# A two-layer interaction tower: field rotations by DMA, a new order of the chunk pipeline, split products as single 512-column instructions

## The edit

It rewrites the loop. Fields are laid out in groups of 16 partitions, so that rotating `x` by 16, 32 and 48 partitions gives the other pairs; six SyncE transfers a chunk make these rotations, and the shuffles go. The second layer takes four `whole` products (three of them one 1536-column instruction) and twelve split ones, in four groups of three; products, casts and subtractions stay single 512-column instructions with a signal each, while the buffers are taken and given back by groups of three. In TensorE's order the last group of a chunk stands in the next iteration, ahead of the first layer's products. The bias of layer 1 becomes a row of `p16`; the direct half is rectified and added in one VectorE instruction. The three parts are made for half a tile at a time, in place in `land`, and the sums over components are taken per tile.

The core of the diff (new constants, loading, weights and the dense layers are left out):

```diff
+            def rotate(c, parity):
+                sp.wait_ge(s_x, 2 * c + 2)
+                for a in range(1, XS):
+                    turn = a * TURN
+                    sp.dma_start(xr[0:P - turn, parity, a, :], xr[turn:P, parity, 0, :]).then_inc(s_rot, 16)
+                    sp.dma_start(xr[P - turn:P, parity, a, :], xr[0:turn, parity, 0, :]).then_inc(s_rot, 16)
...
+            def low_part(c, k):
+                n = c * GROUPS + k
+                for a in range(WIDE):
+                    pool.wait_ge(s_high, n * WIDE + a + 1)
+                    nc.gpsimd.tensor_tensor(low[:, k, a, :], raw[:, k, a, :], high[:, k, a, :].bitcast(F32), ALU.subtract)\
+                      .then_inc(s_low, 1)
...
+                for f in range(min(g, GATHERS_IN) * FIELDS // GATHERS_IN, min(g + 1, GATHERS_IN) * FIELDS // GATHERS_IN):
+                    gather(f)
...
+            def use_split(of, k, last=False):
...
+                for a in range(WIDE):
+                    pe.wait_ge(s_high, n * WIDE + a + 1)
+                    nc.tensor.matmul(psum, w2h[:, j * WIDE + a, :], high[:, k, a, :], start=False, stop=False)
+                    nc.tensor.matmul(psum, w2l[:, j * WIDE + a, :], high[:, k, a, :], start=False, stop=False)
+                for a in range(WIDE):
+                    pe.wait_ge(s_low, n * WIDE + a + 1)
+                    done = nc.tensor.matmul(psum, w2h[:, j * WIDE + a, :], low[:, k, a, :], start=False,
+                                            stop=last and a == WIDE - 1)
+                done.then_inc(s_sused, 1)
+
+            if live(c):
+                pe.wait_ge(s_w123, c + 1)
...
+                for j in range(1, YS):
+                    nc.tensor.matmul(sum2, w2w[:, j, :], whole[:, W1_3 + j - 1, :], start=(j == 1), stop=False)
+            if live(c + 1):
+                if live(c):
+                    pe.wait_ge(s_raw, c * SPLITS + 3)
+                make_y(1, 1)
+            if live(c - 1):
+                use_split(c - 1, GROUPS - 1, last=True)
+            if live(c + 1):
+                use_l1(0)
+                if live(c):
+                    pe.wait_ge(s_raw, c * SPLITS + 6)
+                make_y(1, 2)
+                if live(c):
+                    pe.wait_ge(s_raw, c * SPLITS + 9)
+                make_y(1, 3)
+                pe.wait_ge(s_p16, c + 2)
+                nc.tensor.matmul(misc[:, :], w16[:, :], p16[:, :], start=False, stop=False)
+                use_l1(1)
+                use_l1(2)
+                use_l1(3)
+            if live(c):
+                use_split(c, 0)
...
+                    pe.wait_ge(s_x, 2 * c + 4)
+                    pe.wait_ge(s_z1, c + 2)
...
+            if live(c):
+                use_split(c, 1)
...
+                use_split(c, 2)
...
+            def high_part(of, k):
+                n = of * GROUPS + k
+                if past(n - (GROUPS - 1)):
+                    act.wait_ge(s_sused, n - (GROUPS - 1))
+                for a in range(WIDE):
+                    act.wait_ge(s_raw, n * WIDE + a + 1)
+                    nc.scalar.copy(high[:, k, a, :], raw[:, k, a, :]).then_inc(s_high, 1)
...
+                act.wait_ge(s_l1sum, c * YS + 2 * YS)
+                for half in range(2):
+                    nc.scalar.activation(xr[half * HID:(half + 1) * HID, (g + 1) % 2, 0, :], misc[0:HID, :], ACT.Relu)\
+                      .then_inc(s_x, 1)
...
+            def make_split(of, k):
...
+                if past(n - (GROUPS - 1)):
+                    dve.wait_ge(s_low, n * WIDE - (GROUPS - 1) * WIDE)
+                for a in range(WIDE):
+                    nc.vector.tensor_tensor(raw[:, k, a, :], ytile(j, at), xr[:, at, 1 + a, :], ALU.mult).then_inc(s_raw, 1)
...
+            if live(c - 1):
+                make_split(c - 1, GROUPS - 1)
+            if live(c):
+                dve.wait_ge(s_x, 2 * c + 2)
+                nc.vector.tensor_tensor(whole[:, W1_3:W1_3 + WIDE, :], ybank[:, 1:YS, :], thrice(xr[:, parity, 0, :]),
+                                        ALU.mult).then_inc(s_w123, 1)
...
+            if live(c + 1):
+                dve.wait_ge(s_b, c + 2)
+                make_l1(0)
...
+            if live(c):
+                dve.wait_ge(s_rot, (c + 1) * ROT_DONE)
+                for k in range(GROUPS - 1):
+                    make_split(c, k)
+            if live(c + 1):
+                dve.wait_ge(s_high16, 2 * c + 4)
+                nc.vector.tensor_tensor(p16[at_low, :], raw16, p16[at_high, :].bitcast(F32), ALU.subtract).then_inc(s_p16, 1)
+                for j in range(1, YS):
+                    dve.wait_ge(s_y, (c + 1) * YS + 1 + j)
+                    make_l1(j)
...
-                def shuffle(a):
-                    nc.vector.stream_shuffle(xr[:, parity, a, :], xr[:, parity, 0, :],
-                                             [(i + a) % FIELDS for i in range(FIELDS)]).then_inc(s_shuf, 1)
```

More of the change, by code:

```diff
@@ L51, with live, past @@
 YS, XS = 4, 4
[L52 to L68, removed]
+TURN = 16
+Y_TURN = (((0, 7), (0, 6), (1, 5), (1, 15)), ((1, 8), (0, 12), (0, 15), (1, 3)),
[3 rows of a table added]
+B_TURN = ((0, 6), (1, 3), (0, 15), (1, 0), (0, 12), (1, 13), (0, 0), (1, 14))
+EXTRAS = 24
+EXTRA_Y, EXTRA_B = slice(0, EXTRAS), slice(32, 32 + EXTRAS)
+WIDE = XS - 1
+GROUPS = 4
+SPLITS = YS * WIDE
+W1_3, W_L1, W_0 = 0, 3, 7
+WHOLE_SLOTS = 8
+ROT_DONE = 16 * 2 * WIDE
+HALF_D = D // 2
+FIRST_D = 2 * DD
+GATHERS_IN = 12
 MT1, MT2 = TOP1 // P, TOP2 // P
 HALF = 512
-def whole_summed1(c):
-    return YS if isinstance(c, int) and c == 0 else whole_before(c - 1) + (L1_AT + YS)
+def live(c):
+    return not isinstance(c, int) or 0 <= c < CHUNKS
+def past(value):
+    return not isinstance(value, int) or value > 0
 def mlp_steps():
@@ L107, in dlrm_tower @@
         land = sb("land", [P, FIELDS, D])
-        emb = sb("emb", [P, FIELDS, EMB_TILES * D])
+        land_top = land[:, :, :].rearrange("p f d -> p (f d)").bitcast(BF16)\
+            .rearrange("p (f d two) -> p f d two", f=FIELDS, two=2)
+        parts = sb("parts", [P, D, PARTS, FIELDS], BF16)
         ident = sb("ident", [P, P])
+        identb = sb("identb", [P, P], BF16)
         sel = sb("sel", [PARTS * FIELDS, YS + 1, P], BF16)
-        identb = sb("identb", [P, P], BF16)
         w1t = sb("w1t", [P, YS + 1, CIN])
-        w2t = sb("w2t", [P, YS * XS, CIN])
         w16 = sb("w16", [P, CIN], F32R)
-        bias1 = sb("bias1", [P, 1])
+        w2w = sb("w2w", [P, YS, CIN])
+        w2h = sb("w2h", [P, SPLITS, CIN], F32R)
+        w2l = sb("w2l", [P, SPLITS, CIN], F32R)
         bias2 = sb("bias2", [P, 1])
-        parts = sb("parts", [P, DD, PARTS, FIELDS], BF16)
-        rest = sb("rest", [P, DD, FIELDS])
         stack_raw = sb("stack_raw", [P, 2, N], BF16)
         stack = stack_raw[0:PARTS * FIELDS, :, :]
[L121 to L128, removed]
         at_again, at_low, at_high = slice(32, 64), slice(64, 96), slice(96, P)
@@ L154, in dlrm_tower, with thrice @@
         misc_b = misc[:, :].bitcast(BF16)
+        direct = slice(HID, P)
         def ytile(j, parity):
             return ybank[:, YS if j == 0 and parity else j, :]
+        def thrice(tile):
+            return tile.unsqueeze(1).to_broadcast([P, WIDE, N])
         s_idx = sem("s_idx")
@@ L223, in _ @@
             sp.dma_start(za[0:DENSE, :], dense).then_inc(s_top, 16)
[L225 to L230, removed]
+            def rotate(c, parity):
[4 more added lines that the diff above has]
+                    sp.dma_start(xr[P - turn:P, parity, a, :], xr[0:turn, parity, 0, :]).then_inc(s_rot, 16)
+            with sp.Fori(0, CHUNKS, 2) as c:
+                rotate(c, 0)
+                rotate(c + 1, 1)
             sp.wait_ge(s_act, 2 * (MT1 + MT2 + 1))
@@ L247, in low_parts @@
[L247 to L255, removed]
-                      .then_inc(s_low, 1)
@@ new lines, in iteration @@
+            def iteration(c, g, t=None):
+                if t is not None and g == 0:
+                    next_rows(t + 1)
+                for k in range(GROUPS):
+                    if t is not None and g == 0 and k == GROUPS - 1:
+                        pool.wait_ge(s_parts, 2 * t + 3)
+                    low_part(c, k)
+                if t is None:
+                    return
+                for f in range(min(g, GATHERS_IN) * FIELDS // GATHERS_IN, min(g + 1, GATHERS_IN) * FIELDS // GATHERS_IN):
@@ L300, in make_b @@
[L300 to L316, removed]
@@ new lines, in pe_iteration, with make_y, use_l1 @@
+        def pe_iteration(pe, c, g, t):
+            parity = g % 2
+            sum2 = acc2[:, parity, :]
+            def make_y(to, j):
+                nc.tensor.matmul(ytile(j, (g + to) % 2), sel[:, j, :], stack[:, (g + to) % 2, :],
+                                 start=True, stop=True).then_inc(s_y, 1)
+            def use_l1(j):
+                pe.wait_ge(s_l1, (c + 1) * YS + j + 1)
```

(245 more changed lines are left out.)

346 lines of the change are left out of this document (76 added, 270 removed), and 3 rows, old and new, of the table Y_TURN.

## The computation

```python
e = stack([tbl_f[ids[:, f]] for f in range(32)], axis=1)      # (1024, 32, 64)
def cin(h, h0, W, b):                                         # every pair (h, m), per d
    return relu(einsum('bhd,bmd,ohm->bod', h, h0, W.reshape(128, Hn, 32)) + b[None, :, None])
x1 = cin(e, e, W1, b1)                                        # (1024, 128, 64)
direct2 = cin(x1[:, :64], e, W2, b2)                          # (1024, 128, 64)
z = concatenate([x1[:, 64:], direct2], axis=1).sum(-1)        # (1024, 192)
h = concatenate([z, dense_ctx], axis=1)
y = relu(relu(h @ W_top1 + b_top1) @ W_top2 + b_top2) @ W_top3
```

## Baseline

| before | value |
| --- | --- |
| time, median of 3 | 2477.14 us (2476.98 to 2478.33) |
| the profiled execution: time, span of its profile | 2477.76 us, 2475.6 us |
| busy PE, DVE, ACT, POOL (share of the span) | 2289.5 us (92%), 2393.4 (97%), 1543.1 (62%), 2118.0 (86%) |
| chain that ended last | DVE 35%, PE 34%, issue 15%, POOL 11% |
| 1200 to 1219.5 us: busy PE, DVE, ACT, POOL | 18.25, 19.38, 12.71, 15.54 us |
| start of GpSimd's first subtraction (L254) | 62.20 us |
| 2440 to 2476 us: busy PE, DVE, POOL | 31.79, 10.99, 0.00 us |
| VectorE's subtraction of `p` (L556) | 1095 ns |
| load of `idx`, 128 KB, issue to landing | 2.4 us |

### One profiled run, no edit

How to read it: one execution, slowest core, us unless ns; L and a number is a source line. 1 busy time by engine, 2 the same in 40 slices (tenths; PEclk the granted TensorE clock), 3 DMA queues, 4 the chain that set the end, 5 groups by cost and what they waited for, 6 DMA issues and landing times.

```text
span 2475.6 us, 38091 instructions
## 1 busy us (share of the span) xinstructions
PE 2289.5 (92%) x7880; PEld 1320.3 (53%) x7880; DVE 2393.4 (97%) x4057; ACT 1543.1 (62%) x2705; POOL 2118.0 (86%) x1676
## 2 busy tenths in 40 slices
PE   1999999999999999999999999999999999999998
PEld 0555555555555555555555555555555555555553
DVE  3999999999999999999999999999999999999995
ACT  1666666666666666666666666666666666666662
POOL 5999988998899988999889998999988998787782
PEclk9999999999999999999999999999999999999999
DMA  2000000000000000000000000000000000000000
GB/s 67 5 4 5 21 0 5 4 4 21 2 4 5 4 20 3 4 4 5 19 3 5 4 4 19 4 4 5 21 1 5 4 4 21 0 0 0 0 0 0
DMA packets 40292, 19.29 MB, mean 8 GB/s; under 512 B 34801, under 2 KB 35441, under 8 KB 40114
## 3 DMA queue, kind: packets, MB, share of 16 engines
q0 software_dynamic: 8192, 8.40, 1.7%
q1 hardware_dynamic: 32050, 10.45, 1.7%
HBM read 11.49 MB, written 0.00 MB: 5 GB/s over the span
## 4 chain that ended last, share of the span: by engine, by line
DVE 35%; PE 34%; issue 15%; POOL 11%; DVEq 3%; ACT 2%; POOLq 0%; DMA 0%; ACTq 0%
DVE raw L564 14%; PE acc L308 10%; POOL low L254 9%; DVE whole L543 9%; DVE xr L613 5%; PE misc L308 5%; PE acc L322 4%; PE acc L325 4%; PE acc L323 4%; DVE parts L537 3%; PE ybank L297 2%; ACT high L446 2%; DVE z L572 1%; PE ybank L414 1%; POOL emb L238 1%
## 5 line engine op out<-in xcount | busy, mean ns | idle before, releaser
L254 POOL TENSOR_TENSOR low<-raw,high 128x512 fp32r<-128x512 f32 x1408 | 1871.9, 1357 | 243.5 <-ACT high L446 227.5
L446 ACT CAST high<-raw 128x512 fp32r<-128x512 f32 x1408 | 852.0, 618 | 503.9 <-DVE raw L564 498.5
L564 DVE TENSOR_TENSOR raw<-ybank,xr 128x512 f32<-128x512 f32 x1408 | 899.9, 675 | 4.4 <-ACT xr L459 4.4
L322 PE MATMUL acc<-high,w2h 128*128 128x512 f32 x1408 | 795.4, 565 | 0.0
L308 PE MATMUL acc<-whole,w2t 128*128 128x512 f32 x1280 | 599.9, 599 | 0.0
L325 PE MATMUL acc<-low,w2h 128*128 128x512 f32 x1408 | 554.7, 394 | 0.8 <-POOL low L254 0.8
L323 PE MATMUL acc<-high,w2l 128*128 128x512 f32 x1408 | 553.2, 393 | 0.0
L308 PE MATMUL misc<-whole,w1t 128*128 128x512 f32 x1024 | 523.4, 613 | 9.2 <-DVE whole L543 3.0
L543 DVE TENSOR_TENSOR whole<-ybank,xr 128x512 f32<-128x512 f32 x640 | 411.7, 674 | 0.0
L543 DVE TENSOR_TENSOR whole<-ybank,bsb 128x512 f32<-128x512 f32 x512 | 340.1, 685 | 8.0
L308 PEld LDWEIGHTS acc<-whole,w2t 128*128 128x128 f32 x1280 | 233.1, 190 | 195.6 <-issue 153.5
(11 more groups left out here) (50 smaller groups left out, 1302.3 us busy)
## 6 DMA issues: line engine op xcount, KB each, us to landing
emb<-land SPq DMA_DIRECT2D x7, 1024.0 KB, 5.4
land<-in_tbl,idxs POOLq DMA_INDIRECT x224, 2.4
w2t<-in_W SPq DMA_DIRECT2D x1, 1024.0 KB, 6.2
emb<-in_tbl,idxs POOLq DMA_INDIRECT x32, 2.4
wt<-in_W_top SPq DMA_DIRECT2D x1, 512.0 KB, 6.1
w1t<-in_W1a SPq DMA_DIRECT2D x1, 320.0 KB, 3.7
whole<-in_W1b SPq DMA_DIRECT2D x1, 256.0 KB, 4.6
wt<-in_W_top SPq DMA_DIRECT2D x1, 256.0 KB, 5.7
```

Source lines behind the costliest of these rows:

```text
L254: nc.gpsimd.tensor_tensor(low[:, i % PART_RING, :], raw[:, i % RAW_RING, :], high[:, i % PART_RING, :].bitcast(F32), ALU.subtract)\
L322: nc.tensor.matmul(psum, w2h[:, k, :], high[:, slot, :], start=False, stop=False)
L446: nc.scalar.copy(high[:, i % PART_RING, :], raw[:, i % RAW_RING, :]).then_inc(s_high, 1)
L564: nc.vector.tensor_tensor(raw[:, k % RAW_RING, :], y, x, ALU.mult).then_inc(s_raw, 1)
```

## Timing with the edit

The edit cost 35.0% of the run time.

The changed kernel takes 3343.68 us (3341.47 to 3348.05, 4 runs) against 2477.42 us, a ratio of 1.350 with a 95% interval of 1.348 to 1.352: 866 us slower, where 42 us faster was forecast.

The account below looks back on a forecast made before the run. GpSimd was to bound 84 chunks and the loop through `x` 44: 84 x 18.5 + 44 x 17.0 = 2302 us, plus start 82 and end about 50, 2434 us. Predicted 2435 us, 2365 to 2515 in 8 of 10 cases.

Parts of the forecast that it names:

- GpSimd's rate: GpSimd's pace in the chunk loop: twelve subtractions a chunk at 1.28 us each, 15.4 us, before gathers.
- the 84 chunks with gathers: Twelve chunks of sixteen over seven tiles: GpSimd's subtractions 15.4 us plus gathers about 3.1 us, 18.5 us a chunk.
- the loop through `x`: Rectifications, six transfer issues and their landing, products, the p16 difference, TensorE and signals: about 17.0 us a chunk.
- the other 44: The remaining chunks of the 128, taken to be bound by the loop through `x` at 17.0 us each.
- the start alone, 20 us: Before the first subtraction: a whole tile must be cut into parts first, moving it from 62 to 82 us.
- the end: After the chunk loop: with no half of the dense layers hidden, it costs about 50 us.
- 2.67 gathers at 1.26 us: GpSimd's gather share in twelve chunks of sixteen over seven tiles, put at about 3.1 us a chunk.
- 0.47 us an issue: In the loop through `x`: the time to issue each of the six SyncE transfers a chunk.
- The named way to the other side: GpSimd keeps 1.36 us beside busy VectorE, transfers land late: 84 x 19.4 + 44 x 17.6 + 132, 2536 us; slower 0.31.

## Afterwards

### Why the prediction was wrong

**The main cause, which the forecast did not have.** VectorE's subtraction of `p`, the low part of one row block of the first layer, reads two SBUF operands. The changed kernel lets GpSimd, right behind its gathers, run nine SBUF subtractions without a break, 11.1 us, and in 77 of 128 chunks this one VectorE instruction did not get in until the run was over: 8 to 12 us instead of 1.1, 732 us together. Everything that makes `x` stands behind it. With one of its operands read from PSUM (other numbers, the same size), and nothing else changed, all 128 took 0.695 us and the kernel 2604 instead of 3344 us, so this accounts for 739 of the 866 us lost. The Trainium skill, page "SBUF — State Buffer", section "Who interferes with whom", says that a VectorE instruction with two SBUF inputs contends with a GpSimd instruction that reads SBUF. The Trainium skill, the same page, section "SBUF: two separate sides", says that of these two the one that starts first gets the shared ports for its whole instruction. The trace agrees as far as one instruction goes: with one subtraction waiting behind the running one, the subtraction of `p` took 1.47 to 1.58 us and was done 0.55 us after the running one. It shows more: with two or more of GpSimd's subtractions waiting, VectorE lost to each of them in turn, and in one record it lost to a whole run of nine although it had been issued 0.23 us before that run began.

**The step that failed.** The forecast let GpSimd's rate alone set the 84 chunks with gathers, at 18.5 us, and the loop through `x` only the other 44; that loop was summed with 1.1 us for the subtraction of `p`, the duration in the kernel before. In 77 chunks, behind 77 of the 84 sets of gathers, GpSimd's run made this subtraction take 8 to 12 us, so that each engine then waited for the other: these chunks took 27.4 us in the mean, 683 us more than at 18.5. The 1.1 us are its duration with one of GpSimd's subtractions waiting behind the running one, as in 125 chunks of that kernel. There GpSimd also ran nine in a row (12.39 us in one such run), but the products for it came one to three at a time, between other work of VectorE, so few were ready ahead. The change makes nine products in one burst of 5.5 us, ScalarE casts them all within a few microseconds, and GpSimd, held up by 2 or 3 gathers of 1.26 us, finds them all ready. A duration measured beside one order of the other engine was carried over to another order.

**The clock.** Nothing was put down for it. After 7.3 us of idling TensorE was granted 0.59 of full speed, and the last six passes of the first layer took 4.66 instead of 2.84 us, on the same path. This follows from the shutout: in the run with the PSUM operand the mean of all the first layer's float32 passes was 632 ns instead of 783.

**The second omission.** The forecast charged cutting a tile into parts to the start alone, 20 us. In the loop it comes as eight instructions for each later tile, six of them of 5.3 to 5.5 us and two of 1.7, where the kernel before had pieces of 0.3 to 1.1 us in every chunk. They hold up ScalarE's casts and VectorE's products in about five chunks of each tile, and GpSimd as well: 14 of its subtractions took 5.7 to 5.9 us beside VectorE's pieces, where none took over 1.36 us with small ones. With the shutout gone, making these pieces 32 times smaller, which leaves out most of the cutting for the later tiles, took 172 us off, 2604 to 2432 us. Without the shutout but with the pieces the kernel would still be 5% slower than before, so this term alone was enough to turn the sign.

**What held.** VectorE and GpSimd were rightly seen as the engines the change moves work between. With both omissions taken out (one operand in PSUM, little cutting in the loop) the kernel took 2432.5 us, where 2435 was forecast; but that kernel leaves out work which the full one has to do, so the agreement is with the forecast's own account and not a time that the change could reach as it is. The terms fit about as well: chunks of 16.8 to 17.9 us in the last tile, without gathers (17.0 forecast), nearly all between 16.8 and 18.6 us with them (18.5 forecast), a mean of 1.28 us a subtraction (1.28 forecast). Part of the closeness is luck: the first subtraction starts at 91.9 us instead of 82 and the end takes 42 us instead of 50, one chunk a tile still waits for gathers, and the 0.695 us of the PSUM operand are less than the 1.1 put in. Two terms were off in the working itself: 2.67 gathers at 1.26 us are 3.4 us, not 3.1, and the row named for 0.47 us an issue shows 0.43, while the six rotations' issues, 0.63 us apart, took 3.7 us instead of 2.8. Nor is it shown that the loop through `x` set the chunks without gathers: over 260 us of the last tile TensorE was in the records for 258.6 us, so its own list may have set them.

**The named way to the other side** was a slower GpSimd and late transfers, 2536 us. Neither was it: GpSimd's mean was 1.34 us, and VectorE waited for the rotations only 19 us in the whole run.

**Open.** Why two waiting instructions shut VectorE out and one mostly does not was not settled; no run varied only that number, and two records do not follow it (one of 1.08 us with two waiting, in the kernel before; one of 7.79 us with one waiting, with the gathers issued ahead of the last group). It was not tried either whether it matters that each product, cast and subtraction is an instruction with a signal of its own.

### What to carry to other kernels

Before a VectorE instruction with two SBUF operands is left on the critical path, look at what GpSimd does in that stretch of the new order, and not at the duration it had in the old one. If GpSimd will run a queue of ready SBUF work there, let GpSimd wait for it, read one operand from PSUM, or place the instruction ahead of the run. The wait was run with all the work kept and gained 623 us; the PSUM operand was run for its time alone, with other numbers in it (739 us); placing the instruction ahead was not run. And work that is gathered from every chunk into a few long instructions must still fit into some engine's idle time where it now stands.

### What the runs showed of the hardware

- A 32 x 512 float32 subtraction on VectorE with two SBUF operands took 0.69 us with no GpSimd subtraction running or waiting, 1.1 to 1.6 us with one waiting behind the running one (245 of 246 records), and in the changed kernel 8 to 10 us, to the end of GpSimd's run, with two or three waiting (76 of 76). With one operand in PSUM it was 0.695 us whatever GpSimd did (128 of 128).
- It works the other way too: beside a VectorE subtraction of 128 x 1024 values with two SBUF operands and strided bfloat16 output (5.3 us and more), a GpSimd subtraction took 5.7 to 5.9 us instead of 1.28 (14 of 14).
- GpSimd pays little when VectorE gets in with a short instruction: in the last tile of the changed kernel its nine subtractions took 11.66 us with the subtraction of `p` among them, 11.09 us in the stretch where VectorE was shut out.
- A ScalarE copy of 128 x 1024 bfloat16 values from `land` to `parts`, both at strides, took 5.3 us, while a cast of 128 x 512 dense float32 values took 0.62 us: 5.2 ns against 1.2 ns a value of one partition.
